# Adjacency blocks loaded as two half transfers, each with its own semaphore

## The edit

The load of a block becomes two loads of 512 KB, tiles 0 and 1 and tiles 2 and 3 (4 KB in a row for each partition), each with its own semaphore. VectorE waits for both before it adds a block. TensorE waits for the first ahead of tile 0 and for the second ahead of tile 2; before, it waited once for a block ahead of tile 0.

```diff
--- before.py
+++ after.py
@@ -200,7 +200,7 @@
         x_stage = adj_slots[:, SLOTS - STAGE:SLOTS - STAGE // 2].rearrange("p s t n -> p (s t n)")
         u_stage = adj_slots[:, SLOTS - STAGE // 2:].rearrange("p s t n -> p (s t n)")
 
-        slot_loaded = [sem(f"slot_loaded{s}") for s in range(SLOTS)]
+        slot_loaded = [[sem(f"slot_loaded{s}_{f}") for f in range(2)] for s in range(SLOTS)]
         xu_loaded = [sem(f"xu_loaded{c}") for c in range(CHUNKS)]
         const_loaded = sem("const_loaded")
         masked = sem("masked")
@@ -251,7 +251,8 @@
                     sp.wait_ge(block_used, used)
                 if added:
                     sp.wait_ge(summed, added)
-                sp.dma_start(adj_slots[:, slot], adj[i, j]).then_inc(slot_loaded[slot], 16)
+                sp.dma_start(adj_slots[:, slot, 0:2], adj[i, j, :, 0:2]).then_inc(slot_loaded[slot][0], 16)
+                sp.dma_start(adj_slots[:, slot, 2:4], adj[i, j, :, 2:4]).then_inc(slot_loaded[slot][1], 16)
                 if n in XU_AFTER:
                     load_xu(1 + XU_AFTER.index(n))
                 if n == 8:
@@ -358,7 +359,8 @@
 
             def add_rows(v):
 
-                dve.wait_ge(slot_loaded[v.slot], 16 * v.loads)
+                dve.wait_ge(slot_loaded[v.slot][0], 16 * v.loads)
+                dve.wait_ge(slot_loaded[v.slot][1], 16 * v.loads)
                 if len(opening) < 2:
                     opening.append(v)
                 if opening == [v]:
@@ -530,29 +532,28 @@
                     known[0] = j + 1
                     pe.wait_ge(x1_ready, j + 1)
 
-            def arrived(v):
-
-                pe.wait_ge(slot_loaded[v.slot], 16 * v.loads)
-                return adj_slots[:, v.slot]
+            def arrived(v, t):
+
+                if t % 2 == 0:
+                    pe.wait_ge(slot_loaded[v.slot][t // 2], 16 * v.loads)
+                return adj_slots[:, v.slot, t, :]
 
             def up(k, v, halves, seen, todo):
 
-                blk = arrived(v)
                 if v.i == 0 and v.j % (NB // CHUNKS) == 0:
                     pe.wait_ge(xd_ready, 2 * (v.j // (NB // CHUNKS)) + 2)
                 for t, h in enumerate(halves):
                     todo[h] -= 1
                     yield nc.tensor.matmul(UP[k % 2][h * D:(h + 1) * D, :], feats[:, v.j * TPB + t, 0:D],
-                                           blk[:, t, :], start=not seen[h], stop=not todo[h])
+                                           arrived(v, t), start=not seen[h], stop=not todo[h])
                     seen[h] = True
 
             def column(bank, v, seen, last):
 
-                blk = arrived(v)
                 h = v.i % 2
                 for t in range(TPB):
                     yield nc.tensor.matmul(bank[h * D:(h + 1) * D, :], feats[:, v.j * TPB + t, D:2 * D],
-                                           blk[:, t, :], start=not seen[h], stop=last and t == TPB - 1)
+                                           arrived(v, t), start=not seen[h], stop=last and t == TPB - 1)
                     seen[h] = True
 
             def turn_back(k):
```

## What the kernel has to compute

```python
# x: 8192 x 64, adj: 8192 x 8192, u: 8192 x 64, W: 128 x 64, b: 64
x_drop = x * (u >= 0.1) / 0.9
x = layernorm(x + adj @ x_drop)                       # layer 0
deg = clip(sum(adj, axis=1) + 1.0, 1.0)
h_neigh = (adj @ x + x) / deg                         # layer 1
z = relu(concat([x, h_neigh], axis=1) @ W + b)
out = layernorm(x + z / max(norm(z), 1e-12))
```

## Where the time went without the edit

| | us |
|---|---|
| median of 3 executions | 989.22 (988.5 to 990.16) |
| the profiled execution | 988.07 |
| its span in the profile | 986.3 |
| PE (TensorE matmul) busy | 932.9 (95%) |
| DVE (VectorE) busy | 741.1 (75%) |
| DMA: bytes moved, mean rate | 353.23 MB, 358 GB/s |
| adj loads: count, KB each, issue to landing | 330, 1024.0, 8.5 |

### Profiler output for the unedited kernel

One profiled execution on the slowest core, in us unless ns is written; L12 is line 12 of the kernel. 1 busy time (PEld: TensorE's weight loads), 2 busy tenths in 40 slices (PEclk: granted clock), 3 DMA queues, 4 the chain that ended last, 5 costly groups with the idle time before them and its releaser, 6 DMA issues.

```text
span 986.3 us, 11838 instructions
## 1 busy us (share of the span) xinstructions
PE 932.9 (95%) x4992; PEld 336.6 (34%) x4992; DVE 741.1 (75%) x621; ACT 49.6 (5%) x97; POOL 1.8 (0%) x10
## 2 busy tenths in 40 slices
PE   5779899999999999999999999999999999998993
PEld 1122225433333333333333333333333333344441
DVE  4789999999997969596774865837747795818777
ACT  2100000000000000000000000000000000012111
POOL 0000000000000000000000000000000000000000
PEclk9899999999999999999999999999999999999997
DMA  9999999999999899988999989699799877989941
GB/s 364 408 422 420 421 421 412 375 407 386 401 355 406 315 404 372 423 335 336 418 357 414 361 322 418 269 400 401 293 383 422 316 267 285 316 336 362 421 153 28
DMA packets 57669, 353.23 MB, mean 358 GB/s; under 512 B 14352, under 2 KB 14352, under 8 KB 15376
## 3 DMA queue, kind: packets, MB, share of 16 engines
q1 hardware_dynamic: 49296, 350.38, 88.8%
q10 hardware_dynamic: 8320, 2.10, 0.9%
HBM read 350.36 MB, written 2.10 MB: 357 GB/s over the span
## 4 chain that ended last, share of the span: by engine, by line
PE 78%; DMA 10%; DVE 9%; issue 1%; SPq 1%; ACT 0%; DVEq 0%
PE psum L545 51%; PE psum L554 23%; DMA adj_slots<-in_adj 8%; DVE sums L376 4%; DMA adj_slots<-in_u 2%; PE psum L648 1%; SPq L254 1%; PE psum L633 1%; PE psum L602 1%; PE psum L568 1%; PE psum L574 1%; DVE sums L372 0%; SPq L241 0%; DVE sums L383 0%; DVE feats L465 0%
## 5 line engine op out<-in xcount | busy, mean ns | idle before, releaser
L545 PE MATMUL psum<-adj_slots,feats 128*64 128x512 f32 x2048 | 679.1, 601 | 34.0 <-DMA adj_slots<-in_adj 24.0
L376 DVE TENSOR_TENSOR sums<-sums,adj_slots 128x2048 f32<-128x2048 f32 x224 | 513.0, 2290 | 25.9 <-DMA adj_slots<-in_adj 8.1
L602 PE MATMUL psum<-adj_slots,feats 128*64 128x512 f32 x960 | 420.8, 593 | 0.0
L545 PEld LDWEIGHTS psum<-adj_slots,feats 128*64 128x64 f32 x2048 | 214.3, 138 | 459.1 <-issue 383.9
L554 PE MATMUL psum<-adj_slots,feats 128*64 128x512 f32 x1088 | 254.7, 592 | 0.2 <-DVE feats L416 0.2
L554 PEld LDWEIGHTS psum<-adj_slots,feats 128*64 128x64 f32 x1088 | 82.9, 137 | 152.2 <-issue 149.2
L602 PEld LDWEIGHTS psum<-adj_slots,feats 128*64 128x64 f32 x960 | 130.4, 137 | 0.4
L431 DVE TENSOR_TENSOR agg<-psum,agg 128x512 f32<-128x512 f32 (+1 forms) x49 | 33.8, 689 | 121.4 <-PE psum L554 108.7
L372 DVE TENSOR_TENSOR sums<-adj_slots 128x2048 f32<-128x2048 f32 x16 | 36.7, 2293 | 6.7 <-DMA adj_slots<-in_adj 4.9
L299 ACT COPY agg<-psum 128x512 f32<-128x512 f32 x16 | 9.4, 586 | 588.9 <-PE psum L545 462.0
L407 DVE TENSOR_TENSOR sums_folded<-psum,feats 128x256 f32<-128x256 f32 x16 | 6.8, 422 | 39.4 <-PE psum L574 39.4
(11 more groups left out here) (47 smaller groups left out, 174.2 us busy)
## 6 DMA issues: line engine op xcount, KB each, us to landing
adj_slots<-in_adj SPq DMA_DIRECT2D x330, 1024.0 KB, 8.5
adj_slots<-in_x SPq DMA_DIRECT2D x4, 512.0 KB, 14.8
adj_slots<-in_u SPq DMA_DIRECT2D x4, 512.0 KB, 15.5
out<-feats ACTq DMA_DIRECT2D x8, 256.0 KB, 4.7
w_par<-in_w SPq DMA_DIRECT2D x6, 16.0 KB, 17.1
bias<-in_b SPq DMA_DIRECT2D x1, 32.0 KB, 14.0
```

Of the source, the lines that this page charges most:

```text
L376: nc.vector.tensor_tensor(sums[:, :, :], sums[:, :, :], blk, ALU.add).then_inc(summed, 1)
L545: yield nc.tensor.matmul(UP[k % 2][h * D:(h + 1) * D, :], feats[:, v.j * TPB + t, 0:D], blk[:, t, :], start=not seen[h], stop=not todo[h])
L602: done = nc.tensor.matmul(LOW[k % 2], feats[:, v.j * TPB + t, D:2 * D], adj_slots[:, v.slot, t, :], start=not lows, stop=lows == lows_todo ...
```

## Measured

The edit hardly moved the run time (+0.23%).

| | before | after |
|---|---|---|
| median of 17 executions each, us | 988.99 | 990.40 |
| the profiled execution, us | 988.07 | 990.17 |
| its span, us | 986.3 | 988.4 |
| adj loads: count, KB each, issue to landing in us | 330, 1024.0, 8.5 | 660, 512.0, 9.4 |
| DMA packets | 57669 | 105191 |

The ratio of after to before is 1.0023, 95% interval 1.0017 to 1.0030: slower by 0.23%, which is 2.3 us of 989 (the two medians alone lie 1.4 us apart, but the executions of the kernel after fall in two groups, 989.58 to 990.40 and 991.81 to 992.75 us, and its median is the highest of the lower group; the means, 991.11 and 988.75, lie 2.4 us apart). The time lies in the range that was given, but "no change" was not what came.

What follows compares the result with a forecast made beforehand. TensorE was taken to bound the kernel from about 200 to 865 us, with waits through loads and VectorE's row sums before. 989.2 - 0.97 + 0.8 + 0.3 = 989.3 us; forecast 989.2 us, within 987.2 to 992.5 us.

Steps and rivals of the forecast that it cites:

- no change: Whole kernel: time within 0.2% of the kernel before, forecast as 989.2 us; chance 0.62.
- TensorE bounds the kernel from 200 us to 865 us: About 200 to 865 us: TensorE always busy and never waiting for a load, so loads in halves can't help there.
- the last release: Near 190 us: the row sum that releases TensorE's last awaited load ends as before, since VectorE needs the whole block.
- The cost of the second transfer and its shorter rows: Block loads: 1% slower on 79 us of the chain gives back 0.8 us; SyncE's second issue takes perhaps 0.3 us.
- The gain from the halves: At the last awaited load, issued at 191.13 us: TensorE does half of eight matmuls (1.94 us) early, gaining 0.97 us.
- The early waits: Mostly ahead of the stretch that VectorE or DMA engines pace: TensorE's 24.0 us of waits for blocks are no gain.
- The strongest rival: TensorE's matmul stream: each block's second wait isn't hidden; 1 ns on each of 4096 matmuls adds 4.1 us, 993 us; slower 0.25.

Runs made afterwards that it cites:

- both waits first: The changed kernel, but TensorE waits for both halves ahead of a block's first tile: median 993.05 us, ratio 1.0043 to the kernel before.

## Review

### Why "no change" was wrong

**The main cause.** A row here is what a transfer reads from DRAM in one piece for one partition. The change made a block's rows 4 KB long instead of 8 KB, and shorter rows load more slowly: 409 instead of 421 GB/s between 50 and 100 us, with the DMA engines fully busy in both. With one transfer and one wait for each block, but rows of 4 KB, the kernel alone ran at 1.0030 of the time before (1.0019 to 1.0041), and TensorE was 2.86 us late at the point (235 us before) behind which it waits for no load. With rows of 2 KB it was 1.0141, and 13.93 us late. A load-bound block takes 2.49, 2.56 and 2.71 us with rows of 8, 4 and 2 KB: the 128 rows of 8 KB over 16 DMA engines, 8 for each, become 16 and 32 for each if they are spread evenly, and 0.07 us for 8 more rows and 0.15 us for 16 more are both 9 ns a row. What a row's 9 ns consist of isn't shown.

The Trainium skill, DMA: Bandwidth & Descriptors, section Why small descriptors are slow (HBM only), states a fixed overhead of about 3 cycles a packet and 32 bytes of descriptor metadata for each operation; at the page's 850 MHz and 32 bytes a cycle an estimate from it would be 3.5 ns a row, or 4.7 ns with the metadata, about half of what the load-bound blocks show. It calls joining descriptors into larger packets worth it only up to 256 bytes; here the difference between 8 and 4 KB costs 3 us of 989.

**How the 2.04 us of lateness come about**, from the traces, one profiled execution of each kernel:

| step, from one kernel to the next | us |
|---|---|
| rows of 4 KB in one transfer | +2.86 |
| two transfers on one semaphore instead of one transfer | +1.56 |
| two semaphores, two waits ahead of each block | +0.33 |
| TensorE waits for each half when it comes to it | -2.71 |
| sum: the change | +2.04 |

The first and the last are carried by the timed ratios too: 1.0030 against 1, and 1.0043 without the use of halves against 1.0023 with it. The intervals of the last pair touch at 1.0030. The steps depend on the order in which they are taken, since the kernels wait at different places. The 1.56 us of the second step stand on the two traces alone; the ratios, 1.0040 and 1.0030, have intervals that overlap, and splitting a block while keeping rows of 8 KB, by partitions, halved the load rate and so couldn't show it. The traces show where it arises: 0.23 us is there at TensorE's wait near 202 us, and the rest comes with two waits for loads that end at 229.93 and 232.49 us and that the kernel with one transfer and rows of 4 KB doesn't have. Between the two kernels lie 330 more issues on SyncE and 16 more packets under 512 bytes for each (19632 instead of 14352 in all); which of them delays those loads stays open.

**Point by point.**

- That TensorE bounds the kernel from 200 us to 865 us, and that nothing can change there, was right but for its start: the changed kernel still waits 0.23 us for a load at 201.6 us, and from 235 us on both kernels take 751.3 to 751.4 us.
- That the last release comes no sooner, since VectorE needs whole blocks, was right. It came 2.2 us later (192.92 instead of 190.71 us).
- The cost of the second transfer and its shorter rows is the step that failed. For the rows it was taken, by an estimate that no row backed, as 1% of the 79 us that loads hold on the chain, 0.8 us, and SyncE's second issue as 0.3 us. The slowdown is 3% (421 to 409 GB/s), which already makes 2.3 us of the 79; and the 79 us were too small a base, since loads nearly set the pace in stretches that the chain gives to VectorE (a load every 2.49 us, a row sum every 2.39 us). By 235 us slower rows alone had cost 2.86 us, and with the second transfer 4.42 us, where 1.1 us had been put down.
- The gain from the halves was undersized, with the right mechanism: 2.71 us instead of 0.97. The forecast counted only the last wait near 200 us, and read eight matmuls behind it as one block's; they are those of two. TensorE gains 0.93 us before 194 us and 1.75 us at the last waits. The early waits, which the forecast counted as no gain, shrank far more than they gave: TensorE's waits for blocks sum up to 20.2 us with the halves in use and 29.0 us without. It was luck that the errors in cost and gain nearly cancelled, 2.71 - 4.75 = -2.04, and left the median within the range.
- The strongest rival, a second wait that costs TensorE 1 ns at each of 4096 matmuls, didn't come: sixteen matmuls take 3.43 us in both kernels. The wait that shows is VectorE's: with the loads left alone and one more met wait at each row sum, 15 of them took 42.04 instead of 41.70 us, 23 ns each, and TensorE was 0.37 us late. That kernel's ratio, 1.0006 (0.9997 to 1.0014), can't be told from 1.

### What to carry to other kernels

Before a transfer is cut in parts, see what the cut does to the rows in DRAM. If they get shorter, measure the new rate, and don't price it by the loads' share of the chain of waits alone: two resources within about 4% of each other (2.39 and 2.49 us for a block) swap places on it. Here that share gave too little and the whole stretch of 200 us too much. With rows of 4 KB, 3% slower, 79 and 200 us would give 2.3 and 5.9 us, and 2.86 us were measured; with rows of 2 KB, 9% slower, they would give 6.9 and 17.6 us, and 13.93 us were measured. The more the loads slow down, the more of the stretch they pace alone. Starting on a half did help the engine that waits for blocks, 2.7 us here, so one would look for a cut that keeps the rows long; a cut by partition isn't one, since it nearly halved the load rate. When a large gain and a large cost are suspected behind a small difference, run a kernel that has the cost without the gain.

### What the runs showed of the hardware that was not expected

- Rows of 8, 4 and 2 KB in DRAM load at 421, 409 and 387 GB/s with the DMA engines fully busy (128 rows a block more cost 0.07 us, 384 more 0.22 us; 9 ns a row for each engine if the 16 share them evenly).
- Two transfers of 64 partitions each, rows of 8 KB, load at 220 GB/s instead of 421.
- A wait on a semaphore that is met already costs VectorE 23 ns ahead of a row sum that adds to the result of the one before it (42.04 instead of 41.70 us for 15).
- The end of the kernel has two lengths in these executions. From the point at 235 us to the end the profiled executions took 751.3 to 751.4 us (before, after, both waits first, one semaphore) or 753.0 us (VectorE waiting twice, rows of 4 KB, rows of 2 KB). What sets the last three apart is TensorE's granted clock, behind a wait of 2.7 us for VectorE at about 895 to 910 us that all have. The kernel before, between 890 and 900 us, and its group of matmuls behind that wait:

```profile
890.00:900.00 10.00, 7.30 (x60) 3.43 (x58) 8.94 (x17) 2.21 (x5) 0.00 (x0) 1.00 0.95 340
```

```profile
895.78 1.97 PE L648 MATMUL psum<-w_par,sums 128*64 128x128 f32 x32 [2.70 <-DVE sums L511]
897.58 7.04 PE L554 MATMUL psum<-adj_slots,feats 128*64 128x512 f32 x32
```

The same in the kernel in which VectorE waits twice:

```profile
890.00:900.00 10.00, 7.30 (x54) 4.11 (x50) 8.06 (x16) 1.71 (x5) 0.00 (x0) 0.84 0.97 370
```

```profile
896.14 3.05 PE L649 MATMUL psum<-w_par,sums 128*64 128x128 f32 x32 [2.70 <-DVE sums L512]
898.98 7.67 PE L555 MATMUL psum<-adj_slots,feats 128*64 128x512 f32 x32
```

The mean granted clock of the stretch is 0.84 instead of 1.00, and 0.50 between 898 and 900 us: the lower of the two levels, 1.2 GHz instead of 2.4 GHz. It makes these two groups about 1.7 us longer. Why the same wait of 2.70 us is followed by the lower clock in one execution and not in the other isn't shown. The difference is as large as what is studied here, so lateness is compared at 235 us, ahead of it, and times by the ratios of many executions.
